# Cross-attention and feed-forward on one core: the feed-forward taken in pairs of sequences, on integer codes in both layers

**Profile.** The page is one execution under the profiler, slowest core; times in us unless marked ns, Lnnn a source line. Parts: engine busy times, 40 slices in busy tenths (PEclk is TensorE's granted clock), DMA queues, the critical chain, the costliest instruction groups (busy, mean ns, idle before and its releaser), DMA issues.

```text
span 2179.5 us, 31709 instructions
## 1 busy us (share of the span) xinstructions
PE 2059.2 (94%) x9656; PEld 1676.2 (77%) x9656; DVE 1549.2 (71%) x2294; ACT 1224.8 (56%) x2567; POOL 815.2 (37%) x633
## 2 busy tenths in 40 slices
PE   6779999999999999788999999999999999999999
PEld 6567887888888887566777777777777777777777
DVE  3478888888888886795676667667666666666665
ACT  3266666676666664453555554564555455455453
POOL 1023332333333333453434434443443443444342
PEclk9889999999999999898999999999999999999999
DMA  9712333222332213421011001101101100110100
GB/s 215 167 39 59 102 95 85 77 76 73 100 93 80 83 50 128 150 88 40 1 39 39 6 34 39 39 0 39 39 0 39 39 15 24 39 39 0 39 20 20
DMA packets 148023, 127.87 MB, mean 59 GB/s; under 512 B 88720, under 2 KB 99216, under 8 KB 147936
## 3 DMA queue, kind: packets, MB, share of 16 engines
q1 hardware_dynamic: 147936, 126.89, 19.8%
HBM read 83.21 MB, written 43.65 MB: 58 GB/s over the span
## 4 chain that ended last, share of the span: by engine, by line
PE 36%; issue 9%; POOL 7%; DVE 5%; ACT 1%; DVEq 0%; POOLq 0%; ACTq 0%
PE acc L1533 22%; PE g_bank L1515 7%; PE g_bank L1519 7%; POOL a L1302 3%; DVE y L1430 3%; POOL hT L1295 2%; POOL x L1288 2%; ACT y L1364 1%; PE g_bank L1493 1%; DVE x L1447 1%; DVE w_f L1090 1%; POOL rstds L1110 0%; DVE y L1436 0%; DVE lo_peak L1101 0%; DVE stats L1068 0%
## 5 line engine op out<-in xcount | busy, mean ns | idle before, releaser
L1430 DVE SCALAR_TENSOR_TENSOR y<-g_bank,s_col,y 128x512 f32<-128x512 f32 x768 | 573.9, 747 | 415.3 <-ACT y L1364 381.6
L1533 PE MATMUL acc<-w,a 128*128 128x512 f32 x3072 | 762.2, 397 | 0.2 <-POOL a L1302 0.2
L1533 PEld LDWEIGHTS acc<-w,a 128*128 128x128 f32 x3072 | 576.2, 189 | 138.3 <-POOL a L1302 2.6
L1302 POOL TENSOR_TENSOR a<-y,a 128x512 fp32r<-128x512 f32 x256 | 331.5, 1295 | 613.4 <-ACT a L1377 612.7
L1515 PE MATMUL g_bank<-hT,w 128*128 128x512 f32 x1024 | 415.2, 405 | 31.2 <-DVE y L1430 15.5
L1519 PE MATMUL g_bank<-hT,w 128*128 128x512 f32 x1024 | 404.0, 394 | 0.0
L1364 ACT ACTIVATE y<-g_bank,b_col,s_col 128x512 f32<-128x512 f32 x256 | 199.1, 778 | 322.4 <-PE g_bank L1519 206.1
L1377 ACT ACTIVATE a<-y 128x512 fp32r<-128x512 f32 x256 | 162.2, 634 | 261.7 <-DVE y L1436 261.7
L583 POOL TENSOR_TENSOR prob<-prob,inv 128x1232 f32<-128x1232 f32 x64 | 144.1, 2251 | 432.4 <-DVE inv L765 432.4
L645 ACT ACTIVATE prob<-prob,neg_peak 128x77 f32<-128x77 f32 x1024 | 274.9, 356 | 2.2 <-DVE neg_peak L757 2.2
L1515 PEld LDWEIGHTS g_bank<-hT,w 128*128 128x128 f32 x1024 | 193.6, 189 | 93.8 <-DVE y L1430 26.2
(11 more groups left out here) (90 smaller groups left out, 2210.9 us busy)
## 6 DMA issues: line engine op xcount, KB each, us to landing
x_sb<-in_x SPq DMA_DIRECT2D x16, 1024.0 KB, 6.0
res<-in_x SPq DMA_DIRECT2D x64, 256.0 KB, 3.1
x_kept_dram<-res SPq DMA_DIRECT2D x64, 256.0 KB, 2.0
x<-x_kept_dram SPq DMA_DIRECT2D x16, 1024.0 KB, 5.3
out_x<-x SPq DMA_DIRECT2D x64, 256.0 KB, 2.0
w_codes<-in_fc_q SPq DMA_DIRECT2D x32, 256.0 KB, 3.0
k_kept_dram<-k_out SPq DMA_DIRECT2D x32, 154.0 KB, 6.1
k_diag<-k_kept_dram SPq DMA_DIRECT2D x64, 77.0 KB, 3.5
```

The lines of the kernel that those rows point to most:

```text
L1302: nc.gpsimd.tensor_tensor(a[:, f % 2, LO, :], y[:, f % 2, :], a[:, f % 2, HI, :].bitcast(F32), ALU.subtract).then_inc(a_lo, 1)
L1430: nc.vector.scalar_tensor_tensor(out=y[:, f % 2, :], in0=g_bank[k][:, :], scalar=s1_col[:, k, f:f + 1], in1=y[:, f % 2, :], op0=ALU.mult, ...
L1533: mm = nc.tensor.matmul(acc[:, t, :], a[:, f % 2, s, t * P:(t + 1) * P], w[f][:, W2 + m, :], start=(f == 0 and i == 0), stop=(f == NF - 1 ...
```

**Starting point.**

| profiled execution | PE | DVE | ACT | POOL |
|---|---|---|---|---|
| span 2179.5 us (time 2179.84 us), busy | 2059.2 us, 94% | 1549.2 us, 71% | 1224.8 us, 56% | 815.2 us, 37% |
| of it 120 to 940 us (attention) | 761.91 us | 678.52 us | 532.13 us | 275.76 us |
| of it 1180 to 2120 us (feed-forward) | 932.99 us | 615.38 us | 503.99 us | 402.26 us |

**Computes.**

```python
x = x + xattn(layernorm(x), ctx, ctx, mask, w_q, b_q, w_k, b_k, w_v, b_v, w_out, b_out)   # 16 heads, 77 keys
x = x + ffn(layernorm(x), ...)

def ffn(x, ln_gamma, ln_beta, fc1_q, fc1_scales, fc1_bias, fc2_q, fc2_scales, fc2_bias):
    h = layernorm(x) * ln_gamma + ln_beta
    w1 = ((fc1_q - 128).reshape(4, 128, 2048) * fc1_scales[:, None, :]).reshape(512, 2048)
    y = silu(h @ w1 + fc1_bias)
    w2 = ((fc2_q - 128).reshape(16, 128, 512) * fc2_scales[:, None, :]).reshape(2048, 512)
    return x + 0.5 * (y @ w2 + fc2_bias)
```

**Change tried.** Attention also unpacks the codes: in each sequence it loads one step's FC1 and FC2 codes, converts them, splits them on GpSimd, sums the squares of the LO part, and stores both parts in DRAM. The feed-forward loads the HI codes once, and the LO codes of each step anew into one buffer for each layer. It takes two sequences at a time: each group of matmuls goes to a tile of two banks, four such tiles in turn, FC1 and FC2 groups alternating. Both layers multiply by unscaled codes in two passes (three where any LO code is not zero). FC2's output is transposed, and each of its four pieces is scaled and added in SBUF in each step, two pieces by VectorE, two by ScalarE and GpSimd. The residual is transposed by TensorE too. SiLU is one ScalarE function. The output tensor is transposed and turned back outside the kernel's run.

```diff
 attention, SP, in each sequence b:
+                keep_codes(b - 1, FC2)
+                load_codes(b, FC1)
...
+                keep_codes(b, FC1)
+                load_codes(b, FC2)
 attention, POOL, in each sequence and for each of the two layers:
+                nc.gpsimd.tensor_tensor(code_split[:, HI, :], code, nothing[:, :].to_broadcast([P, DM]),
+                                        ALU.add).then_inc(code_hi, 1)
+                nc.gpsimd.tensor_tensor(code_split[:, LO, :], code, code_split[:, HI, :].bitcast(F32),
+                                        ALU.subtract).then_inc(code_lo, 1)
+                nc.gpsimd.tensor_tensor(code, code_split[:, LO, :].bitcast(F32), code_split[:, LO, :].bitcast(F32),
+                                        ALU.mult).then_inc(code_squared, 1)
+                nc.gpsimd.tensor_tensor(lo_squares[:, :], lo_squares[:, :], code, ALU.add).then_inc(code_summed, 1)
 attention, DVE, at its end:
+                ff.residuals_under(dve)
+                ff.row_sum(dve, lo_squares)
+                ff.know_lo(dve)
 feed-forward:
+PAIRS = BATCH // 2
+LAG = 2
+SLOTS = 4
+        hT = sb("hT", [P, 2, KT, 2, SEQ], F32R)
+        lo1, lo2 = sb("lo1", [P, DM], F32R), sb("lo2", [P, DM], F32R)
+        banks = [ctx.enter_context(nc.psum_tensor(f"banks{i}", [P, 2, 512], F32)) for i in range(SLOTS)]
 SP:
+            def load_lo1(n, f):
+                wait(sp, g_full, n * KT)
+                sp.dma_start(lo1[:, :].bitcast(F32), ff.codes_dram[f, :, FC1, LO, :].bitcast(F32)).then_inc(lo1_in, 16)
+            def load_lo2(n, f):
+                wait(sp, z_full, n * KT)
+                sp.dma_start(lo2[:, :].bitcast(F32), ff.codes_dram[f, :, FC2, LO, :].bitcast(F32)).then_inc(lo2_in, 16)
...
             def start():
+                for f in range(NF):
+                    ff.load_codes(sp, f)
+                load_lo1(0, 0)
+                load_lo2(0, 0)
+            def body(p, par):
...
+                for f in range(NF):
+                    if follows(p) or f < NF - 1:
+                        load_lo1(p * NF + (f + 1), (f + 1) % NF)
+                    z = back(p, par, f, LAG)
+                    if z:
+                        load_lo2(z[3] + 1, (z[2] + 1) % NF)
 POOL:
+                nc.gpsimd.tensor_tensor(a[:, f % 2, LO, :, :], y[:, f % 2, :, :], a[:, f % 2, HI, :, :].bitcast(F32),
+                                        ALU.subtract).then_inc(a_lo, 1)
+                nc.gpsimd.tensor_tensor(zT[par][:, i, :, :], zT[par][:, i, :, :], tmp[:, e, :, :],
+                                        ALU.add).then_inc(z_pooled, 1)
 ACT:
+                nc.scalar.activation(y[:, f % 2, :, :], y[:, f % 2, :, :], ACT.Silu).then_inc(silu_done, 1)
+                nc.scalar.activation(tmp[:, e, :, :], banks[slot_of(("Z", f, i))][:, :, :], ACT.Copy,
+                                     scale=ff.s2_half[:, i, g:g + 1]).then_inc(z_scaled, 1)
 DVE:
+                nc.vector.scalar_tensor_tensor(out=zT[par][:, i, :, :], in0=banks[slot_of(("Z", f, i))][:, :, :],
+                                               scalar=ff.s2_half[:, i, g:g + 1], in1=zT[par][:, i, :, :],
+                                               op0=ALU.mult, op1=ALU.add).then_inc(z_added, 1)
 PE:
+            def fc1(p, f, k, lo):
+                banks_free(p, ("G", f, k))
...
+                if k == 0:
+                    pe.wait_ge(lo1_in, (p * NF + f) * 16 + 16)
+                to = banks[slot_of(("G", f, k))]
+                cols = slice(k * P, (k + 1) * P)
+                passes = [(c[f][:, FC1, cols], HI), (c[f][:, FC1, cols], LO)]
+                if lo:
+                    passes = [(lo1[:, cols], HI)] + passes
+                for i, (codes, part) in enumerate(passes):
+                    for j in range(2):
+                        mm = nc.tensor.matmul(to[:, j, :], codes, hT[:, part, k, j, :],
+                                              start=(i == 0), stop=(i == len(passes) - 1))
+                mm.then_inc(g_full, 1)
+            def fc2(p, f, i, lo):
...
+                if i == 0:
+                    pe.wait_ge(a_lo, n + 1)
+                    pe.wait_ge(lo2_in, n * 16 + 16)
...
+            def body(p, par, lo):
                 for f in range(NF):
+                    for k in range(KT):
+                        fc1(p, f, k, lo)
+                        fc2(p, f, k, lo)
+                    for (j, k), at in TURN_AT.items():
+                        if at == f and follows(p):
+                            turn(p, j, k)
```

More of the change, by code:

```diff
@@ L26 @@
 HI, LO = 0, 1
-C_LO, C_HI, W2 = 0, 1, 2
+FC1, FC2 = 0, 1
 PASSES = ((HI, HI), (HI, LO), (LO, HI))
@@ L50 @@
 LAST = BATCH - 1
-AHEAD = 2
-UNDER = AHEAD
-LOADS = 4
+UNDER = 2
 class AttentionHead:
@@ L471, in attention @@
         exp_done, totalled, inverted, normed = (sem(n) for n in ("exp_done", "totalled", "inverted", "normed"))
+        code_i = sb("code_i", [P, DM], I32)
+        code = code_i[:, :].bitcast(F32)
+        code_split = sb("code_split", [P, 2, DM], F32R)
+        lo_squares = sb("lo_squares", [P, DM])
+        nothing = sb("nothing", [P, 1])
+        code_in, code_kept, code_consts = sem("code_in"), sem("code_kept"), sem("code_consts")
+        code_made, code_hi, code_lo, code_squared, code_summed = (
+            sem(n) for n in ("code_made", "code_hi", "code_lo", "code_squared", "code_summed"))
         block = ctx.enter_context(nc.Block())
@@ L535, in store_x2, with load_codes, keep_codes @@
                                  res[:, t, :]).then_inc(x2_out[t], 16)
+            def load_codes(b, layer):
+                step = b * 2 + layer
+                wait(sp, code_summed, step)
+                if layer == FC1:
+                    sp.dma_start(code_i[:, :].rearrange("p (k n) -> p k n", n=P),
+                                 one(ff.q1.rearrange("(k p) (f n) -> f p k n", p=P, n=P), b)
+                                 .rearrange("o p k n -> (o p) k n")).then_inc(code_in, 16)
+                else:
+                    sp.dma_start(code_i[:, :], one(ff.q2.rearrange("(f p) n -> f p n", p=P), b)
+                                 .rearrange("o p n -> (o p) n")).then_inc(code_in, 16)
+            def keep_codes(b, layer):
+                if exists(b):
+                    step = b * 2 + layer
+                    sp.wait_ge(code_lo, step + 1)
+                    sp.dma_start(one(ff.codes_dram, b)[:, :, layer, :, :].rearrange("o p s n -> (o p) s n").bitcast(F32),
+                                 code_split[:, :, :].bitcast(F32)).then_inc(code_kept, 16)
             def start():
@@ L592, in body @@
                 add_bo(b - 1, 0)
+                split_codes(b, FC1)
                 norm(b, 2)
                 add_bo(b - 1, 1)
+                leave_codes(b, FC1)
                 norm(b, 3)
@@ L597, in body @@
                 add_bo(b - 1, 2)
+                split_codes(b, FC2)
                 norm(b + 1, 0)
                 add_bo(b - 1, 3)
+                leave_codes(b, FC2)
             def end():
-                ff_head.on_gpsimd(pool)
+                ff.under_gpsimd(pool)
                 for t in range(TT):
                     add_bo(LAST, t)
-                for f in range(UNDER):
-                    ff_head.code_lo(pool, f)
+                ff.any_lo(pool)
             run(pool, start, body, end)
@@ L683, in body @@
                     q_his(b + 1, g)
+                    if g in (0, 2):
+                        make_codes(b, (FC1, FC2)[g // 2])
                     if g == 2:
@@ L1176, in feed_forward, with bank_order @@
-def feed_forward(nc, head, out):
+PAIRS = BATCH // 2
+LAG = 2
+SLOTS = 4
+Z_ON_DVE = (0, 2)
+Z_ON_ACT = (1, 3)
+TURN_AT = {(j, k): (5, 11)[j] + k for j in range(2) for k in range(KT)}
+TURNS = 2 * KT
+def bank_order():
+    order = []
+    for f in range(NF):
+        for k in range(KT):
+            order += [("G", f, k), ("Z", f, k)]
+        order += [("T",) + jk for jk, at in TURN_AT.items() if at == f]
+    return order
+BANK_ORDER = bank_order()
+PLACE = {use: n for n, use in enumerate(BANK_ORDER)}
@@ new lines, with turn_number, in_use, slot_before @@
+PER_PAIR = len(BANK_ORDER)
+assert PER_PAIR % SLOTS == 0
+def turn_number(j, k):
+    return j * KT + k
+def in_use(p, use):
+    kind, f, k = use
+    if not isinstance(p, int):
+        return True
+    if kind == "T":
+        return p < PAIRS - 1
+    if p < 0:
+        return False
+    if kind == "Z":
+        return p > 0 or f >= LAG
+    return p < PAIRS
+def slot_before(p, use):
+    at = PLACE[use] - SLOTS
+    while True:
+        q, place = (p, at) if at >= 0 else (p - 1, at + PER_PAIR)
+        if isinstance(q, int) and q < 0:
+            first_turn = PER_PAIR - TURNS
+            return (q, ("T0", place - first_turn, 0)) if place >= first_turn else None
+        if in_use(q, BANK_ORDER[place]):
+            return q, BANK_ORDER[place]
+        at -= SLOTS
@@ L1189, in feed_forward @@
+def feed_forward(nc, ff, out):
     with ExitStack() as ctx:
```

(238 more changed lines are left out.)

662 lines of the change are left out of this document (251 added, 411 removed).

**Outcome.** The kernel now needs 10.8% more time.

The kernel takes 2418.43 us (median of four runs, 2407.67 to 2420.58) against 2179.89 us: 1.108 times the time before, 95% interval 1.1056 to 1.1103, or 239 us more.

The account below looks back on a forecast made before the run. Each feed-forward step was bound by the single-buffered LO load: +15 us over 128 steps, +40 queued codes, -15 third pass, -16 idleness, +10 deciding, +10 unpacking, +5 pair boundaries, +15 last steps: +64, so 2240 us, range 2140 to 2310.

Parts of the forecast that it names:

- a step of 9.8 us instead of 8.1 us: Feed-forward pair-step: 3.2 us for the LO load plus 6.6 us for seven groups; 8.1 us if nothing else binds.
- the other engines fit beneath: Feed-forward step: GpSimd needs at most three instructions of 2.6 us, VectorE five of 1.5 us plus about 1 us smaller work.
- Matmul pace and saving: Feed-forward on TensorE: 32 matmuls instead of 40 at 0.235 us, plus four transposes; 200 us less if nothing else binds.
- 5 us for all: Feed-forward, passages from one pair of sequences to the next: claimed to add 5 us in total.
- 2030 us: Follow-up's expectation, not the prediction's: changed kernel without LO waits, at steps of about 8.3 us, takes about 2030 us.
- Start of the stage and end of attention: Before the first FC1 group: 8 MB of queued codes about 40 us, deciding on LO 10 us, unpacking in attention 10 us.
- The way to the other side: Feed-forward LO load lands in about 2 us, step 8.7 us, kernel about 2100 us; faster was given 0.20.

**Why the prediction was wrong.**

The direction and the main cause were right, the time was not: 2240 us predicted, 2140 to 2310 as the range, 2418 us measured. A step here is one slice of 128 hidden features for two sequences: eight groups of four matmuls, FC1 and FC2 in turn, and in some steps a turn, eight transposes for the next pair. **The main cause of the measured outcome is that the first FC1 group of a step waits for a single-buffered load of LO codes, which no pass uses and whose 3.0 us cannot begin before the step before has done its last FC1 group.** With the waits for these loads taken out, of FC1 and FC2, and the loads left in, the kernel took 2188.45 us, 1.0047 times the time before instead of 1.108: the waits cost 225 of the 239 us. In the changed kernel FC2's wait hardly shows (under 8 us in all), but it stands right behind: with two buffers for FC1's codes alone the kernel took 2371.96 us, and TensorE waited 169 us for FC2's load instead.

This wait the prediction had, as a step of 9.8 us instead of 8.1 us. **The step that failed is that every step would take these 9.8 us: "the other engines fit beneath" it, and the clock was given no term.** The mean was 11.64 us. With only the places changed at which the next pair is prepared, 129 us came back, and the long steps went from 27 to 7; with only the gap filled with matmuls, 43 us came back, and the steps slowed by the clock alone went from 28 to none. Together they come near the miss of 178 us, but the two were not run together, and they need not add up.

- *Matmul pace and saving.* The prediction took 0.235 us for a matmul and 8.1 us for a step with nothing in its way. A group of four takes 0.93 us at full clock, and with the LO waits out, steps take 7.46 us without a turn and 8.34 us with one, where nothing else holds them. This held.
- *A step of 3.2 us for the load plus seven groups, 9.8 us.* It held in 68 of the 123 steps from the fourth on, which are 10.0 us long on average, and the turns are hidden in the gap, as said.
- *What was left out, the larger part: the order of the preparation.* "The other engines fit beneath" was argued from sums of work per step. The sums were right (GpSimd's three instructions 2.4 us each, VectorE's five 1.28 us each), but not all waits come from sums. In the changed kernel GpSimd's part of the next pair's layer norm stands in front of a step's subtraction while it waits for something that VectorE does last in that step; and the residual that TensorE transposes at the end of a step is made only then. TensorE waits 2.1 to 4.5 us in three steps of a pair for these, and is slow behind (of the 14 waits at the subtraction's place, two in a pair, the profile puts 5 down to GpSimd and 9 to "issue"); with the step in which one pair passes into the next, four steps of a pair are 14.0 to 16.0 us long. The 27 such steps are 142 us above 9.8 us each. With only these places changed the kernel took 2287.08 us, 129 us less, and only the passages from pair to pair stayed long. Those seven cost 35 us above 9.8 us each, where the prediction had 5 us for all.
- *What was left out, the smaller part: the clock.* The prediction priced idle time as idle time only. Of 53 waits of 2.1 to 2.6 us for the load (those with no other wait just behind), 28 were followed by groups of four matmuls at 1.6 to 2.1 us instead of 0.93 us, and such a step took 11.5 us; the other 25 were not. With eight matmuls whose result is thrown away put into the gap, such steps fell to 9.9 us and the kernel by 43 us, with 768 matmuls more. None of 41 waits of 1.2 to 1.5 us, in steps with a turn, was followed by slow groups. The Trainium skill, TensorE: Matmul & The Clock Gate, Part 1, describes the same two levels, 1.2 GHz after idleness and 2.4 GHz after sustained work; the granted clock of 0.50 in such a slow stretch and of 1.00 behind it agrees with it.
- *Why 2188 us and not 2030 us without the LO waits.* The waits for GpSimd's subtraction are there too (5.2 us each on average, 78 us in all), and for the residual 31 us. With the places changed as well the kernel took 2120.25 us. That explains 70 us of the 158 us; the rest is open.
- *Start of the stage and end of attention.* The prediction had 10 us for unpacking in attention, 10 us for deciding whether LO is used, and 40 us for the codes that are queued ahead of the first LO load: 60 us. Measured: the last projection of attention starts 16.7 us later (894.2 instead of 877.5 us), and the first FC1 matmul 38.4 us later, with 17.7 us of waiting for the first LO load. So 21.7 us came for the last two terms and not 50 us: the summing of the LO squares' rows, with which the deciding starts, began at 899.1 us, the loads were issued from 900.8 us on, and all had landed 27.6 us later, with the transposes running beside them. Without the LO waits the first FC1 matmul came at 915.2 us instead of 928.4 us.
- *The way to the other side,* a load that lands in 2 us, did not happen: the median is 3.0 us, the shortest 2.7 us. The Trainium skill, DMA: Bandwidth & Descriptors, Anatomy of one DMA, gives for transfers issued from GpSimd's queue 2.0 us that do not depend on size plus the bytes at 436 GB/s; for 256 KB that is an estimate of 2.6 us, from that page. These loads are issued from SP's queue; the trace is a little above the estimate, and the measurement decides.

What stays open: how the 166 to 225 us of the LO wait divide exactly between idleness (209 us of waiting in front of FC1 in the trace of the changed kernel, not all of which would go) and slow clock, as the filling touched the clock only, and only where it fitted; why only about half of the gaps of 2.2 us were followed by slow matmuls; and the 90 us between 2120 us and 2030 us in the kernel without both causes, where TensorE waits 94 us for VectorE.

**What to carry to other kernels.**

Before a sum of work per engine is believed, look for a loop that closes over a transfer: a load into a single buffer, issued when the last reader is done and awaited by the next reader, puts its latency, less what lies between, into every step, however little it carries and even if its data isn't used. Then look for places where an engine's order holds an instruction that waits for what another engine does last in the same step: all that stands behind it waits too, and a sum of work does not show it. Last, give a gap on TensorE a second term beside its idle time, for matmuls at the lower clock behind it: here 1.6 us in about half of the steps with a gap of 2.2 us.

**What the runs showed of the hardware.**

In the changed kernel 28 of 53 gaps of about 2.2 us were followed by matmuls at the pace of 1.2 GHz, and none of 41 gaps of about 1.3 us. With the preparation in other places it was 16 of 59 gaps of about 2.2 us, and none of 54 short ones.

The residual's instruction on VectorE (one SBUF input, 128x512, float32) took 533 ns at best and up to 2617 ns in the changed kernel, while VectorE's additions from PSUM stayed at 1.28 us. On the timeline of the changed kernel two of them take 3.40 us beside two GpSimd instructions, and end 0.3 us after these:

```profile
1435.90 4.85 POOL L1390 TENSOR_TENSOR zT<-zT,z_part 128x1024 f32<-128x1024 f32 x2
...
1437.64 3.40 DVE L1218 TENSOR_SCALAR xb<-xb,u_scale,u_shift 128x512 f32<-128x512 f32 x2
```

At 1549.86 us, with GpSimd idle, one took 0.53 us. In the kernel without both causes, where GpSimd is busiest, the median was 2556 ns, longer than one of GpSimd's 2.4 us additions; with the LO waits in and the preparation in the same other places it was 540 ns. The Trainium skill, SBUF — State Buffer, SBUF: two separate sides, says that VectorE's two-port modes and GpSimd take a shared port pair in turn, each for a whole instruction; these durations agree with it. No run took GpSimd's work away to show it by itself.
